# Values of a batch moved in transfers of 112 partitions instead of 103

## The diff under test

Each transfer moves 112 partitions instead of 103, at the start and at each change of batch. Rows 103 to 111 of `v_all` are now moved as well, so the memset that clears rows 96 to 127 of the values covers all four parts instead of one.

```diff
--- before.py
+++ after.py
@@ -36,6 +36,7 @@
 HALF_PAIRS = PAIRS // DT
 
 ROWS = 103
+MOVED_ROWS = 112
 TILE_ROWS = [ROWS, ROWS, PAIR_KEYS - 2 * ROWS]
 SPLIT = KEYS - ROWS
 ST_PER_GROUP = 2 * len(TILE_ROWS)
@@ -397,8 +398,8 @@
             def next_v(c, b, g):
 
                 sp.wait_ge(pv_psum, GROUPS * c + (g + 1 + CREDIT["pv_psum"]))
-                sp.dma_start(v_cur[0:ROWS, 2 * g:2 * g + 2, :, :, :],
-                             v_all[0:ROWS, b + 1, 2 * g:2 * g + 2, :, :, :]).then_inc(v_ready[g], 16)
+                sp.dma_start(v_cur[0:MOVED_ROWS, 2 * g:2 * g + 2, :, :, :],
+                             v_all[0:MOVED_ROWS, b + 1, 2 * g:2 * g + 2, :, :, :]).then_inc(v_ready[g], 16)
 
 
 
@@ -445,8 +446,8 @@
             sp.wait_ge(v_fixed, 4)
             sp.wait_ge(zeroed, 2)
             for g in range(GROUPS):
-                sp.dma_start(v_cur[0:ROWS, 2 * g:2 * g + 2, :, :, :],
-                             v_all[0:ROWS, 0, 2 * g:2 * g + 2, :, :, :]).then_inc(v_ready[g], 16)
+                sp.dma_start(v_cur[0:MOVED_ROWS, 2 * g:2 * g + 2, :, :, :],
+                             v_all[0:MOVED_ROWS, 0, 2 * g:2 * g + 2, :, :, :]).then_inc(v_ready[g], 16)
             bounce_q(1, 1, 0, 0)
             bounce_q(1, 1, 1, 0)
             bounce_q(1, 1, 0, 1)
@@ -512,7 +513,7 @@
             pool.wait_ge(pool_init, 7)
 
             for b in range(BATCH):
-                last = pool.memset(v_all[96:P, b, :, 3, 0, :], 0.0)
+                last = pool.memset(v_all[96:P, b, :, :, 0, :], 0.0)
             last.then_inc(v_fixed, 1)
 
             def normalise_x(n):
```

## The computation

```python
def reference(x, ctx, mask, g_xattn, g_ffn, ...):
    q = layernorm(x) @ W_Q + b_Q
    k = ctx @ W_K + b_K
    v = ctx @ W_V + b_V
    sim = einsum('bhqd,bhkd->bhqk', q, k) / sqrt(16)
    attn = softmax(where(mask, -inf, sim))
    out = einsum('bhqk,bhkd->bhqd', attn, v) @ W_O + b_O
    x = x + tanh(g_xattn) * out
    n = layernorm(x)
    h = silu(n @ wg.T) * (n @ wu.T)      # hidden width 768
    return x + tanh(g_ffn) * (h @ wd.T)
```

## Baseline

| | before |
|---|---|
| time, median of 3 (lowest to highest) | 455.37 us (453.52 to 455.91) |
| span of the profiled execution | 453.5 us |
| busy: PE, DVE, ACT, POOL | 400.8, 298.8, 231.8, 96.2 us (88, 66, 51, 21%) |
| granted TensorE clock, 40 slices of 11.3 us, in tenths | 9998956999998999999999999999999999999999 |
| `v_cur` from `v_all`: 16 transfers of 103 KB | issue 0.8 to 4.7 us each for the first 4, 0.6 to 0.7 for the other 12 |
| `q_scratch` from `q_lo`, `q_hi`: 128 rows, 128 KB | 2.5 and 3.8 us from issue to landing (medians) |
| PE waiting for `q_stack` from `neg_max_t` | 14.9 us, once |
| PE waiting for `q_stack` from `q_scratch` | 6.5 us in 5 waits |

### Its profile

The page is one execution under the profiler, slowest core; times in us unless marked ns, Lnnn a source line. Parts: engine busy times, 40 slices in busy tenths (PEclk is TensorE's granted clock), DMA queues, the critical chain, the costliest instruction groups (busy, mean ns, idle before and its releaser), DMA issues. The chain is left out here.

```text
span 453.5 us, 8142 instructions
## 1 busy us (share of the span) xinstructions
PE 400.8 (88%) x2374; PEld 213.4 (47%) x2374; DVE 298.8 (66%) x706; ACT 231.8 (51%) x421; POOL 96.2 (21%) x96
## 2 busy tenths in 40 slices
PE   1798508999989999989999989998999999999993
PEld 1455302354543553443544534435566566566553
DVE  5678502877856858747768567615969779778661
ACT  2183205666554566546655655765734444443440
POOL 8429380332060060150230400001011011001000
PEclk9998956999998999999999999999999999999999
DMA  7386039412031030030120210000001101101111
GB/s 202 75 193 154 23 96 328 149 58 68 22 100 31 0 117 13 22 119 0 36 85 20 78 53 3 0 1 0 3 1 46 46 0 46 46 0 46 48 46 49
DMA packets 31239, 27.48 MB, mean 61 GB/s; under 512 B 5936, under 2 KB 30688, under 8 KB 31216
## 3 DMA queue, kind: packets, MB, share of 16 engines
q1 hardware_dynamic: 31072, 27.08, 20.0%
q0 software_dynamic: 144, 0.12, 0.2%
HBM read 16.32 MB, written 9.02 MB: 56 GB/s over the span
## 5 line engine op out<-in xcount | busy, mean ns | idle before, releaser
L606 ACT ACTIVATE probs<-st_bank 103x512 f32<-103x512 f32 (+1 forms) x192 | 105.4, 595 | 64.9 <-PE st_bank L925 64.1
L785 DVE TENSOR_REDUCE neg_max<-mx_bank 128x2 f32<-128x308 f32 x256 | 105.0, 470 | 48.5 <-PE mx_bank L910 48.2
L925 PE MATMUL st_bank<-q_stack,k_stack 128*103 128x512 f16 (+1 forms) x192 | 71.6, 401 | 17.1 <-DMA q_stack<-neg_max_t 14.9
L910 PE MATMUL mx_bank<-k_stack,q_stack 126*128 (+1 forms) x256 | 69.5, 306 | 8.6 <-DMA q_stack<-q_scratch 6.5
L939 PE MATMUL pv_bank<-probs,v_cur 128*32 128x512 f32 x512 | 69.7, 617 | 0.3 <-ACT probs L606 0.3
L132 POOL TENSOR_TENSOR var_eps<-mean_var,eps 128x4 f32<-128x4 f32 x16 | 3.2, 201 | 285.6 <-DVE mean_var L151 285.6
L1435 ACT ACTIVATE n_silu<-n_gate_bank 128x512 f32<-128x512 f32 x48 | 28.6, 597 | 58.5 <-PE n_gate_bank L1526 58.4
L910 PEld LDWEIGHTS mx_bank<-k_stack,q_stack 126*128 126x128 f16 x256 | 21.7, 99 | 66.1 <-DVE neg_max L785 40.9
L1486 DVE SCALAR_TENSOR_TENSOR n_hidden<-n_up_bank,n_silu 128x512 f32<-128x512 f32 x48 | 32.8, 684 | 26.4 <-PE n_up_bank L1526 26.2
L925 PEld LDWEIGHTS st_bank<-q_stack,k_stack 128*103 (+3 forms) x192 | 24.0, 129 | 43.0 <-DMA q_stack<-neg_max_t 15.3
L1540 PE MATMUL n_down_bank<-w_d,n_h_hi 128*128 128x256 f16 x192 | 42.9, 273 | 0.9 <-DVE n_h_lo L1466 0.9
(11 more groups left out here) (123 smaller groups left out, 543.4 us busy)
## 6 DMA issues: line engine op xcount, KB each, us to landing
q_stack<-q_scratch SPq DMA_DIRECT2D x48, 128.0 KB, 2.6
out_dram<-x_sb SPq DMA_DIRECT2D x7, 512.0 KB, 2.9
x_sb<-in_x_dram SPq DMA_DIRECT2D x1, 2560.0 KB, 10.2
q_scratch<-q_hi SPq DMA_DIRECT2D x16, 128.0 KB, 3.8
q_scratch<-q_lo SPq DMA_DIRECT2D x16, 128.0 KB, 2.5
v_cur<-v_all SPq DMA_DIRECT2D x16, 103.0 KB
x_sb<-in_x_dram SPq DMA_DIRECT2D x3, 512.0 KB, 5.7
ctx<-in_ctx_t_dram SPq DMA_DIRECT2D x4, 308.0 KB, 5.1
```

What stands on the lines that cost most here:

```text
L606: act.activation(probs[0:n, i % (2 * ST_PER_GROUP), :], st_bank[i % 2][0:n, :], ACT.Exp, scale=EXP_SCALE).then_inc(exp_done, 1)
L785: dve.tensor_reduce(neg_max[:, t, 2 * p:2 * p + 2], mx_bank[m % 3][:, 0:PAIR_KEYS].rearrange("q (r k) -> q r k", r=2), AX.X, ALU.max, nega ...
L910: pe.matmul(mx_bank[m % 3][:, 0:PAIR_KEYS], q_stack[0:MAX_ROW, parity, p, P * t:P * t + P], k_stack[0:MAX_ROW, p // HALF_PAIRS, b, p % HAL ...
L925: pe.matmul(st_bank[i % 2][0:m, :], k_stack[:, p // HALF_PAIRS, b, p % HALF_PAIRS, ROWS * tile:ROWS * tile + m], q_stack[:, parity, p, :], ...
```

## On the chip

The edit saved 4.9% of the run time.

| | before | after |
|---|---|---|
| time, median of 4 (lowest to highest) | 454.44 us (453.26 to 455.91) | 432.75 us (429.99 to 434.75) |
| ratio to before, 95% interval | | 0.9505 [0.9471, 0.9539] |
| span of the profiled execution | 453.5 us | 431.9 us |
| SyncE issuing the first four value transfers | 11.87 us | 3.18 us |
| first scores on TensorE | 68.47 us | 55.21 us |

It shows start, length, instruction and, in brackets, idle time before it.

What follows compares the result with a forecast made beforehand. The prediction took the kernel, where the change acts, to be bound by SyncE's DMA queue, not an engine. Gains of 14.3 (start), 2.5 (clock) and 4 us (batch changes), together 20.8 us, gave 434.5 us, between 430 and 441.

Steps and rivals of the forecast that it cites:

- the start of the scores: At the start, the maxima no longer wait in SyncE's queue and TensorE's first scores come earlier: 14.3 us.
- the clock: Behind the first scores, without the idling TensorE's granted clock should not fall from full to 0.65: 2.5 us taken.
- the changes of batch: At three later batch changes, query transfers queue behind the last values; 4 of TensorE's 5.7 us of waits gained.
- a single DMA engine: In the value transfers, 103 rows drain one after another in about 4.65 us, 45 ns a row.
- The sum's 3 us for the four issues: At the start, SyncE's issuing of the four value transfers falls from 11.87 us to about 3 us.
- The wider memset: On GpSimd, the wider clearing falls where the engine idles and costs nothing.

## Review

### Why the prediction was right

The prediction was 434.5 us, 20.8 us less than before; measured were 432.75 against 454.44 us, 21.7 us less. The main cause of the outcome is SyncE's queue: four transfers of 103 rows held it for 11.87 us and the transfer behind them for 4.65 us more, where with 112 rows it was 3.18 and 0.59 us. The four stood ahead of the maxima that TensorE's first scores wait for. The evidence on the row count is the clearest: measured beside each other, 103 rows gave 455.5 us, 104 gave 432.6 and 113 gave 459.8 (one run).

The path was right, the start of the scores above all. That the total came within 1 us is partly luck: the start and the clock behind it gave 15.5 us instead of 16.8, the changes of batch 7.3 instead of 4, the other chunks 0.5 that nobody looked for and that stay unexplained, and the feed-forward took back 1.8.

**How the rows are spread.** The prediction read a single DMA engine, 45 ns a row, out of the 4.65 us of 103 rows, and the DMA engines' busy share bears it out. Where only 103-row transfers were under way before the change, the DMA engines' mean busy share was 0.07, about one sixteenth (the columns are stretch, sum, PE, PEld, DVE, ACT, POOL, clock, DMA, GB/s):

```profile
50.00:57.00 7.00, 3.18 (x14) 1.97 (x12) 2.41 (x11) 1.18 (x4) 2.80 (x2) 0.93 0.07 22
```

A row is 1 KB, and 1 KB in 45.1 ns is 22.7 GB/s, the 22 GB/s of this line. The first value transfer of the first change of batch has the DMA engines to itself in these stretches of before, after and the kernel with 104 rows:

| rows | stretch | moved in it (GB/s times length) | DMA's mean busy share | GB/s | packets, under 512 B |
|---|---|---|---|---|---|
| 103 | 109.5 to 114.4 us | about 91 of 103 KB | 0.06 | 19 | 91, none |
| 112 | 94.1 to 94.9 us | all | 0.49 (0.88 from 94.3 to 94.6) | 143 | 128, 16 |
| 104 | 94.6 to 95.3 us | all | 0.56 (0.71 from 94.7 to 95.2) | 152 | 117, 13 |

By these shares of 16 engines about one is busy with 103 rows, 14 with 112 (the 0.88) and 11 with 104 (the 0.71), on average over the stretch; 113 rows go as 103 do (0.07, 22 GB/s). Neither the amount moved nor a multiple of 16 decides. That the divisors of the row count decide, as the theories of two runs have it, fits the two slow counts and the two fast ones; no other was run. The sum's 3 us for the four issues rests on this spreading of 112 rows, for which nothing in the trace of before gives a figure. What the runs showed in its place: the four issues took 3.18 us in after and 2.59 us with 112 rows at the start alone, 0.61 us each (medians), and in after the data landed 2.3 us (median) after an issue began.

**The start of the scores.** Forecast: 14.3 us. Measured in the two traces: 68.47 - 55.21 = 13.26 us. The queue did what was foreseen: its four issues fell from 11.87 to 3.18 us. The missing 1 us is that the maxima were ready at 52.0 us instead of 50.2 us. TensorE had waited 2.05 us for queries up to 40.62 us, ahead of the first value transfer, where the kernel before waited 0.55 us up to 40.47; behind that longer wait its granted clock was 0.57 between 41 and 45 us, where the kernel before had 1.00; before (first line) and after (second):

```profile
41.00:45.00 4.00, 4.00 (x23) 2.33 (x22) 3.85 (x10) 1.36 (x3) 4.00 (x2) 1.00 0.51 170
41.00:45.00 4.00, 4.00 (x14) 1.70 (x12) 2.54 (x6) 0.69 (x1) 4.00 (x2) 0.57 0.71 236
```

In the kernel before, a low clock came earlier, 0.63 from 36 to 40 us, and cost nothing, since TensorE still came to the queries 0.55 us before they arrived. This doesn't come from the change: with only the order of the transfers altered, 103 rows and the old memset, the maxima were ready at 51.9 us too, and with 112 rows at the start alone at 50.6 us. That the queue's order is the mechanism was shown by sending the same slow transfers after the maxima: the first scores then started at 55.12 us.

**The clock.** Forecast: 2.5 us. Before, TensorE stood idle for 15 us and then ran at a granted clock of 0.50 until about 76.5 us. After, the clock was 1.00 from the first scores to the end of chunk 0. From its first scores to the end of chunk 0 took 104.59 - 68.47 = 36.12 us, after 89.09 - 55.21 = 33.88 us: 2.24 us. What else in that stretch may have changed was not separated from the clock.

**The changes of batch.** It was forecast that the queries of the next batch no longer queue behind slow value transfers, which gives back 4 us of three waits of 5.7 us together. Measured: chunks 2, 4 and 6 are together 7.31 us shorter, the term that was most mis-sized. First, the waits fell further than forecast, from 2.06, 1.99 and 1.69 us to 0.43 us in one, which is 5.3 us. Half of the queries' transfers, `q_scratch` from `q_hi`, landed 3.8 us after their issue before and 1.7 us after (medians). Second, what followed the first wait was left out: in the kernel before, TensorE's clock fell behind it, to 0.61 from 137.4 to 140 us, as the same eight matmuls of values show, before (first fence) and after (second):

```profile
137.44 1.47 PE L939 MATMUL pv_bank<-probs,v_cur 128*32 128x512 f32 x8
...
144.49 1.06 PE L939 MATMUL pv_bank<-probs,v_cur 128*32 128x512 f32 x8
```

```profile
120.10 1.06 PE L940 MATMUL pv_bank<-probs,v_cur 128*32 128x512 f32 x8
```

Behind the other two waits the granted clock stayed at 1.00 (200.5 to 206 and 262.2 to 266 us), but with the slow rows at the batch changes alone another execution dipped behind its second wait instead, to 0.69 from 181.5 to 187 us: its chunk 4 took 33.49 us, its chunk 2 32.10 us. That kernel took 438.5 us, between 455.5 with 103 rows everywhere and 432.6 with 104, so the changes of batch are worth about 6 us and the start about 17 of the 22.9.

**What was given back.** Not forecast: 1.8 us in the feed-forward. The gate and up matmuls of its first tiles ran at a granted clock of 0.53 from 290.8 to 294.3 us, timeline of TensorE after:

```profile
290.33 0.70 PE L1527 MATMUL n_gate_bank<-xt_hi,w_gu 128*128 128x512 f16 x2 [2.26 <-DVEq L1451]
290.83 1.06 PE L1527 MATMUL n_gate_bank<-xt_lo,w_gu 128*128 128x512 f16 x2
...
294.18 0.60 PE L1527 MATMUL n_gate_bank<-xt_lo,w_gu 128*128 128x512 f16 x2
```

The kernel before has the same idle time there (2.25 us) and 0.59 us for the same pair of matmuls. The dip comes and goes between executions: with 104 rows the feed-forward took 431.1 - 288.8 = 142.3 us, without it; with 113 rows it was there. The four executions without it include two with spread rows and the wider memset, so neither is enough to bring it on; what does stays open. The wider memset cost nothing, as forecast: with 104 rows it was in too, and GpSimd still idled 12.73 us behind it (14.20 us before).

### What to carry to other kernels

Look at the partition count of each transfer: here 103 and 113 rows were drained one after another, 45.1 and 44.4 ns a row at a mean busy share of the DMA engines of 0.07, and one row more than 103 (104) or nine (112) took the queue's hold away, from 11.9 us for four issues to 3.6 with 104 and 3.2 with 112. Other row counts were not run. A transfer's price is what stands behind it in its queue, so read the queue's timeline for issues that are far longer than their neighbours', and follow what the next one was needed for. Reordering moves such a block elsewhere; here the new order alone brought 5 us, and spreading the rows 23.

### What the runs showed of the hardware

- A slow transfer does not hold the queue at once. The four issues of 103 rows take 0.80, 1.76, 4.49 and 4.68 us, and a transfer of another kind behind them 4.65 us (5.02 us behind 113 rows). Three transfers at a change of batch, which waits for TensorE keep 5.4 us apart, are issued in about 0.65 us each and never hold it; there the queries' data are late (and with 113 rows the maxima, by 0.6 us at most).
- The page's count of packets under 512 B grew only where transfers were fast: against 103 rows, each transfer has 12 more packets under 512 B with 104 rows, 15 more with 112, none more with 113. With 112 rows in the four transfers at the start alone there are 60 more in all, again 15 each. The transfer counted alone has 13 with 104 rows and 16 with 112. What these packets carry, no view shows.
- Alone on the DMA engines, 103 rows of 1 KB were not all moved after 4.9 us at 19 GB/s; 112 rows took 0.8 us at 143 GB/s and 104 rows 0.7 us at 152 GB/s.
- Issuing 104 rows takes longer than 112: 0.83 us a transfer against 0.57 us, medians of the twelve at the changes of batch. It had no effect on the time.
- TensorE's granted clock fell behind some idle times of 2 us and not behind others of the same length: before, it was 0.61 behind 2.06 us (137.4 to 140 us) and 1.00 behind 1.99 us (200.5 to 206 us); after, it was 0.57 behind a wait of 2.05 us (41 to 45 us); in the feed-forward it fell in two of the six executions profiled, to 0.53 (290.8 to 294.3 us, after) and 0.62 (318 to 322 us, 113 rows).
